# Four blocks of 256 tokens in place of five of 128 to 256, a third buffer for B*du, and part of the last block's sums on TensorE and ScalarE

## What was changed

The blocks become four of 256 tokens. `bu` has three buffers in place of two. In the last block (block 3) the LayerNorm means and variances are summed by four accumulating TensorE products each, where VectorE made a reduction first; all LayerNorms share one buffer of squares. The first sum of every run over n is now a scaled copy by ScalarE (`cy`); in block 3 every second piece, that is the second half of the tokens, is scaled by ScalarE into a small buffer `ys` (two slots, in the space of q) and added up in a PSUM bank by TensorE products with the identity (`ya`; the first of a run is `yo`, which holds that bank until the block's `fin`). `fin` and `yt` now go by four channel groups and 128 tokens. All four order lists are new.

```
-SIZES = (128, 256, 256, 256, 128)
+SIZES = (256, 256, 256, 256)
+TENSOR_Y = (3,)
+TENSOR_SUMS = 3
-NBU, NHS = 2, 4
+NBU, NHS = 3, 4
...
+def by_tensor(i, c):
+    tcs = SIZES[c] // P
+    return c in TENSOR_Y and (i % 2 == 1)
+
+
+def by_scalar(i, c):
+    return by_tensor(i, c) or i // (SIZES[c] // P) % NS == 0
...
# TensorE
                 elif s == "mean0":
-                    pe.wait_ge(s_xsum[0], 2 * c + 2)
-                    mm(psum("mean0", 0, c)[:, 0:tb], mean_w, sm0[:, 0:tb], True, True).then_inc(s_mean[0], 1)
+                    if c >= TENSOR_SUMS:
+                        pe.wait_ge(s_x[c % 4], 16 * (c // 4) + 16)
+                        for k in range(KH):
+                            m = mm(psum("mean0", 0, c)[:, 0:tb], mean_w, xx[:, c % 4, k, 0:tb], k == 0, k == KH - 1)
...
+                elif s in ("yo", "ya"):
...
+                    pe.wait_ge(s_cy, N_CY[at, c])
+                    for j in range(JG):
+                        m = mm(psum("yo", f, c)[:, j * P:(j + 1) * P], ys[:, (N_YA[at, c] - 1) % 2, j * P:(j + 1) * P], ident,
+                               n == 0 and j == 0, False)
+                    m.then_inc(s_ya, 1)
...
# VectorE
                     dve.wait_ge(s_tp, p + 1)
-                    if n == 0:
-                        dve.wait_ge(s_ct, c + 1)
-                        after(dve, s_yt, NP * (c - 1) + 2 * jg + 2)
-                        V.tensor_scalar(y, psum("tp", i, c)[:, :], ct[:, c % 2, tc, 0:1], None, ALU.mult).then_inc(s_stt, 1)
+                    if by_scalar(i - tcs, c):
+                        dve.wait_ge(s_cy, N_CY[i - tcs, c])
+                        if n > 1:
+                            dve.wait_ge(s_stt, N_ST[i, c] - 1)
                     else:
...
# ScalarE
+                elif s == "cy":
+                    tc = i % tcs
+                    jg, n, K = unit(i // tcs, c)
+                    act.wait_ge(s_tp, PIECES[c] + i + 1)
+                    act.wait_ge(s_ct, c + 1)
+                    if by_tensor(i, c):
+                        act.wait_ge(s_tyd, 4 * NB)
+                        after(act, s_ya, N_YA[i, c] - 2)
+                        y = ys[:, (N_YA[i, c] - 1) % 2, :]
...
+                    A(y, psum("tp", i, c)[:, :], ACT.Copy, scale=ct[:, c % 2, tc, n:n + 1]).then_inc(s_cy, 1)
```

More of the change, by code:

```diff
@@ new lines @@
+    tp:54/1 tp:55/3 gu:9++/2 tp:56/1 tp:57/3 down:7++
+    """,
+    """
+    mean0++/1 down:8+ tp:58-/2 tp:59-/3 g:0/0 tp:60-/2 var0++ tp:61-/2 down:9+ g:1/0 tp:62-/2 tp:63-/3 dx:2/1
+    yt:2-/2 yt:3-/3 dx:3/0 tp:0/2 tp:1/3 ffn1- mean1+/1 tp:2/2 tp:3/3 wout:0- tp:4/2 tp:5/3 wout:1- var1+ tp:6/0
+    tp:7/2 router++/3 wout:2- winx:0+/0 tp:8/1 tp:9/2 winx:1+/3 tp:10/0 tp:11/1 updelta++/2 lora++/0 experts++
+    tp:12/1 tp:13/3 wout:3- winx:2+/0 g:2/1 tp:14/2 tp:15/3 base++ tp:16/0 tp:17/1 tp:18/2 tp:19/3 winx:3+/0
@@ new lines @@
+    tp:57/1 gu:9++/2 tp:58/0 tp:59/1 g:0+/3 down:7++ tp:60/0 tp:61/1 down:8++
+    """,
+    """
+    tp:62-/0 tp:63-/1 g:1/2 yt:2-/0 yt:3-/1 tp:0/3 tp:1/2 down:9+ dx:2/0 dx:3/1 tp:2/3 tp:3/3 ffn1- tp:4/0
+    mean1+/2 tp:5/0 tp:6/3 wout:0- var1+ tp:7/0 tp:8/3 wout:1- winx:0+/0 tp:9/1 tp:10/2 winx:1+/3 tp:11/0
+    tp:12/1 tp:13/2 wout:2- tp:14/0 tp:15/1 tp:16/2 tp:17/3 wout:3- tp:18/0 tp:19/1 winx:2+/2 winx:3+/0 tp:20/1
+    tp:21/3 tp:22/1 tp:23/3 tp:24/1 tp:25/3 tp:26/1 tp:27/3 tp:28/1 tp:29/2 g:2/3 tp:30/1 tp:31/2 yt:0/0 yt:1/1
@@ new lines @@
+    tp:16/1 tp:17/3 ya:13 tp:18/1 wout:3- tp:19/0 tp:20/1 tp:21/3 ya:15 ffn1 tp:22/0 tp:23/1 ya:17 tp:24/0 ya:19
+    tp:25/3 tp:26/0 ya:21 tp:27/1 ya:23 tp:28/0 tp:29/3 ya:25 tp:30/1 ya:27 tp:31/0 g:3/3 yt:0/0 tp:32/1 ya:29
+    tp:33/3 tp:34/0 tp:35/1 ya:31 tp:36/2 tp:37/0 yo:3/3 tp:38/1 tp:39/2 ya:35 ya:37 ya:39 tp:40/0 tp:41/1
+    wout:0 tp:42/0 tp:43/1 tp:44/2 wout:1 tp:45/0 tp:46/1 tp:47/2 ya:41 ya:43 tp:48/1 tp:49/0 ya:45 tp:50/2
+    ya:47 tp:51/1 ya:49 ya:51 tp:52/0 tp:53/1 tp:54/2 tp:55/1 ya:53 ya:55 tp:56/0 tp:57/1 ya:57 tp:58/0 tp:59/1
@@ L127 @@
+    ya:59 tp:60/0 tp:61/1 ya:61 tp:62/0 tp:63/1 yt:2/0 ya:63 wout:2 wout:3
     """,
@@ L145 @@
[L145 to L149, removed]
@@ L181 @@
-    st:14 sc:18 st:15 sc:19 fin:0 fin:1 st:16 sc:20 sc:21 st:17 out- st:18 sc:22 st:19 sc:23 st:20 sc:24 st:21
-    sc:25 st:22 sc:26 st:23 sc:27 st:24 sc:28 st:25 sc:29 st:26 sc:30 st:27 sc:31 st:28 st:29 st:30 st:31 fin:2
-    fin:3 out
+    xsum0+ mean0+ sqsum0+ var0+ ab:1+ ab:2+ ab:3+ ab:4+ router+ power+ experts+ xsum0++ gu:0+ gu:1+ gu:2+ gu:3+
+    gu:4+ gu:5+ gu:6+ gu:7+ gu:8+ mean0++ gu:9+ sqsum0++ var0++ x1+ xsum1+ router++ mean1+ power++ experts++
+    """,
+    """
+    xsum0++ sqsum1 gu:0+ gu:1+ var1 gu:2+ conv:0 conv:1 conv:2 conv:3 rms gu:3+ gu:4+ dt_c:0 gu:5+ dt_c:1 g:0
@@ new lines @@
+    st:30 st:31 sc:38 gu:4++ fin:0 fin:1 sc:39 sc:40 st:34 gu:5++ st:35 st:36 st:37 st:38 st:39 sc:41 sc:42
+    st:40 st:41 g:3 sc:43 sc:44 st:42 st:43 sc:45 sc:46 sc:47 st:44 st:45 gu:6++ rms+ st:46 st:47 sc:48 sc:49
+    sc:50 sc:51 sc:52 st:48 st:49 sc:53 st:50 st:51 gu:7++ st:52 st:53 dt_c:0+ sc:54 sc:55 gu:8++ st:54 st:55
+    sc:56 sc:57 gu:9++ st:56 st:57 sc:58 sc:59
+    """,
+    """
+    mean0++ dt_c:1 sc:60- st:58- st:59- sc:61- sc:62- st:60- g:0 sc:63- st:61- sc:0 x1+ var0++ xsum1+ st:62-
@@ new lines @@
+    st:63- g:1 fin:2- fin:3- sc:1 sc:2 sc:3 sc:4 dt_c:2 sc:5 mean1+ st:2 st:3 sc:6 sqsum1+ st:4 st:5 dt_c:3 sc:7
+    sc:8 st:6 st:7 var1+ router++ sc:9 sc:10 sc:11 st:8 st:9 sc:12 st:10 st:11 sc:13 sc:14 power++ experts++
+    st:12 st:13 out- sc:15 sc:16 sc:17 st:14 st:15 g:2 sc:18 sc:19 st:16 st:17 st:18 st:19 sc:20 sc:21 sc:22
+    gu:0++ st:20 st:21 sc:23 sc:24 g:3 st:22 st:23 sc:25 sc:26 st:24 st:25 gu:1++ sc:27 sc:28 gu:2++ sc:29 sc:30
+    st:26 st:27 st:28 sc:31 st:29 sc:32 gu:3++ sc:33 st:30 st:31 sc:34 sc:35 fin:0 fin:1 sc:36 sc:37 sc:38 sc:39
@@ new lines @@
+    sc:40 sc:41 st:34 st:35 sc:42 sc:43 st:36 st:37 sc:44 st:38 st:39 sc:45 gu:4++ st:40 st:41 sc:46 sc:47
+    gu:5++ sc:48 st:42 sc:49 st:43 st:44 rms+ sc:50 st:45 st:46 gu:6++ sc:51 sc:52 st:47 st:48 sc:53 st:49 st:50
+    dt_c:0+ st:51 sc:54 st:52 st:53 sc:55 sc:56 gu:7++ st:54 st:55 dt_c:1+ sc:57 sc:58 st:56 st:57 gu:8++ sc:59
+    sc:60 st:58 st:59 gu:9++ sc:61 sc:62 g:0+ sc:63 st:60 st:61
+    """,
+    """
+    sc:0 st:62- st:63- sc:1 sc:2 g:1 fin:2- fin:3- sc:3 sc:4 x1+ st:2 sc:5 sc:6 sc:7 dt_c:2 sc:8 sc:9 st:3 sc:10
@@ new lines @@
+    st:4 sc:11 mean1+ st:5 st:6 sc:12 sc:13 st:7 st:8 var1+ dt_c:3 sc:14 sc:15 st:9 st:10 sc:16 sc:17 st:11
+    st:12 st:13 sc:18 sc:19 sc:20 st:14 st:15 st:16 st:17 sc:21 sc:22 st:18 st:19 out- sc:23 sc:24 sc:25 sc:26
+    st:20 st:21 sc:27 st:22 st:23 sc:28 st:24 st:25 sc:29 st:26 st:27 sc:30 st:28 st:29 sc:31 sc:32 sc:33 st:30
+    st:31 g:2 fin:0 fin:1 sc:34 sc:35 g:3 sc:36 sc:37 st:34 sc:38 sc:39 st:35 sc:40 st:36 st:37 st:38 st:39 g:0+
+    sc:41 sc:42 sc:43 g:1+ st:40 st:41 st:42 st:43 sc:44 sc:45 sc:46 st:44 sc:47 sc:48 sc:49 st:45 st:46 sc:50
@@ new lines @@
+    rms+ st:47 st:48 sc:51 st:49 sc:52 st:50 st:51 sc:53 sc:54 dt_c:0+ st:52 st:53 sc:55 sc:56 st:54 st:55 sc:57
+    sc:58 st:56 st:57 dt_c:1+ sc:59 sc:60 st:58 sc:61 st:59 sc:62 st:60 st:61 sc:63
+    """,
+    """
+    sc:0 st:62- st:63- sc:1 fin:2- fin:3- sc:2 sc:3 sc:4 g:2 st:2 sc:5 dt_c:2 sc:6 sc:7 sc:8 sc:9 st:4 sc:10
+    sc:11 st:6 st:8 st:10 sc:12 sc:13 sc:14 st:12 sc:15 sc:16 sc:17 st:14 dt_c:3 sc:18 sc:19 st:16 sc:20 st:18
+    sc:21 sc:22 out- st:20 sc:23 sc:24 sc:25 sc:26 sc:27 sc:28 st:22 sc:29 st:24 sc:30 st:26 sc:31 sc:32 st:28
@@ L184 @@
+    sc:33 st:30 sc:34 sc:35 sc:36 g:3 fin:0 sc:37 sc:38 fin:1 st:34 sc:39 st:36 sc:40 st:38 sc:41 sc:42 sc:43
+    st:40 sc:44 sc:45 sc:46 st:42 sc:47 st:44 sc:48 sc:49 st:46 sc:50 sc:51 st:48 sc:52 st:50 sc:53 sc:54 sc:55
+    st:52 sc:56 st:54 sc:57 sc:58 st:56 sc:59 sc:60 st:58 sc:61 sc:62 st:60 sc:63 st:62 fin:2 fin:3 out
     """,
@@ new lines @@
+    gu:3 bc:0- bc:1- bc:2- bc:3- gu:4 dt_a:0- dt_c:0- gu:5 dt_a:1- dt_c:1- g:0- exp:0- exp:1- gu:6 exp:2- gu:7
+    exp:3- exp:4- save:0- exp:5- save:1- exp:6- cy:0- exp:7- save:2- mean0+ exp:8- gu:8 cy:1- exp:9- var0+ gu:9
+    exp:10- exp:11- save:3- save:4- g:1- updelta+ experts+ power+ dt_a:2- dt_c:2- exp:12- exp:13- save:5-
+    dt_a:3- dt_c:3- mean1 exp:14- var1 exp:15- save:6- exp:16- exp:17- save:7- exp:18- winx:0 exp:19- exp:20-
+    gu:0+ exp:21- save:8- exp:22- save:9- tap:0 winx:1 exp:23- exp:24- save:10- tap:1 exp:25- exp:26- save:11-
@@ new lines @@
+    csilu:0 exp:27- exp:28- save:12- exp:29- save:13- exp:30- winx:2 exp:31- save:14- csilu:1 exp:32- tap:2
+    exp:33- winx:3 exp:34- exp:35- save:15- save:16- gu:1+ exp:36- exp:37- save:17- gu:2+ exp:38- exp:39-
+    save:18- gu:3+ csilu:2 tap:3 g:2- exp:40- gu:4+ cy:32- cy:33- exp:41- exp:42- save:19- gu:5+ csilu:3 exp:43-
+    save:20- exp:44- g:3- exp:45- exp:46- wx save:21- exp:47- save:22- exp:48- exp:49- rms save:23- gu:6+ bw
```

(190 more changed lines are left out.)

229 lines of the change are left out of this document (60 added, 169 removed).

## The program it belongs to

```
xn = layernorm(x)
x  = x + L0_attn(xn) + L0_ffn(xn)      # gate/up/down products, a power series, experts
xn = layernorm(x)
x  = x + L1_attn(xn) + L1_ffn(xn)

# L1_attn: 1024 channels, 16 states each
xc, gate = split(xn @ W_in.T);  u = silu(conv4(xc))
ts, B, C = split(u @ W_x.T), each rms-normed;  dt = softplus(ts @ W_dt.T + b_dt)
state[t] = state[t-1] * exp(dt[t] * A) + dt[t] * u[t] * B[t]       # per channel and state n
y[t]     = sum over n of state[t] * C[t, n]
out      = ((y + u * D) * silu(gate)) @ W_out.T
```

## Baseline

| | before |
|---|---|
| median of 3 runs | 825.75 us |
| the profiled execution's own time | 825.72 us |
| its span in the profile | 823.9 us |
| TensorE matmul busy | 731.1 us (89%), 4310 instructions |
| TensorE weight load busy | 647.9 us (79%) |
| VectorE busy | 635.7 us (77%) |
| ScalarE busy | 546.3 us (66%) |
| GpSimd busy | 563.7 us (68%) |
| moved by DMA | 108.64 MB, mean 132 GB/s |
| first scan starts, last scan starts | 172.6 us, 806.8 us |

### Profiler output for the unedited kernel

The page is one execution under the profiler, slowest core; times in us unless marked ns, Lnnn a source line. Parts: engine busy times, 40 slices in busy tenths (PEclk is TensorE's granted clock), DMA queues, the critical chain, the costliest instruction groups (busy, mean ns, idle before and its releaser), DMA issues. The chain is left out here.

```text
span 823.9 us, 14514 instructions
## 1 busy us (share of the span) xinstructions
PE 731.1 (89%) x4310; PEld 647.9 (79%) x4310; DVE 635.7 (77%) x889; ACT 546.3 (66%) x1486; POOL 563.7 (68%) x542
## 2 busy tenths in 40 slices
PE   2999999999899999999999899989588967758975
PEld 1998898788788889889888789988377856647874
DVE  3235251457687899977989988888999999998994
ACT  1232172378978767996786477987787689677760
POOL 0010021268976868899879776999899979998981
PEclk9999999989999999999999999999789998879996
DMA  9775454443214643344534315443514211223200
GB/s 229 257 263 191 153 179 179 142 167 141 89 65 154 206 141 117 126 155 141 180 103 129 116 53 186 159 153 117 182 51 142 77 53 52 78 77 129 95 35 14
DMA packets 47271, 108.64 MB, mean 132 GB/s; under 512 B 5377, under 2 KB 15945, under 8 KB 47193
## 3 DMA queue, kind: packets, MB, share of 16 engines
q1 hardware_dynamic: 36297, 95.28, 34.0%
q10 hardware_dynamic: 10896, 12.42, 5.2%
HBM read 105.53 MB, written 2.16 MB: 131 GB/s over the span
## 5 line engine op out<-in xcount | busy, mean ns | idle before, releaser
L1241 POOL TENSOR_TENSOR bu<-du,Bb 128x1024 f32<-128x1024 f32 (+1 forms) x160 | 308.3, 1929 | 50.5 <-DVE hs L950 47.7
L950 DVE TENSOR_TENSOR_SCAN hs<-dA,bu 128x512 f32<-128x512 f32 x256 | 303.4, 1212 | 32.8 <-ACT dA L1149 8.4
L1149 ACT ACTIVATE dA<-dt,negA 128x255 f32<-128x255 f32 (+1 forms) x640 | 243.4, 421 | 99.2 <-DVE hs L950 97.6
L593 PE MATMUL fr<-xn,ring 128*128 128x256 f32 (+1 forms) x1240 | 232.7, 345 | 15.1 <-DMA ring<-chunks 5.9
L593 PEld LDWEIGHTS fr<-xn,ring 128*128 128x128 f32 x1240 | 201.2, 196 | 36.6 <-DVE yacc L965 6.1
L596 PE MATMUL fr<-cst,hs 128*128 128x128 f32 x1024 | 154.1, 294 | 41.3 <-DVE yacc L965 24.0
L965 DVE SCALAR_TENSOR_TENSOR yacc<-fr,ct,yacc 128x512 f32<-128x512 f32 x240 | 170.0, 738 | 12.5 <-PE fr L596 11.5
L596 PEld LDWEIGHTS fr<-cst,hs 128*128 128x128 f32 x1024 | 126.5, 151 | 64.1 <-DVE yacc L965 33.4
L1177 POOL TENSOR_TENSOR h<-h,sig 128x256 f32<-128x256 f32 (+1 forms) x50 | 30.9, 620 | 128.6 <-ACT sig L998 119.8
L593 PE MATMUL acc<-h,down_sb 128*128 128x256 f32 (+1 forms) x400 | 76.5, 338 | 1.6 <-POOL h L1177 0.9
L593 PEld LDWEIGHTS acc<-h,down_sb 128*128 128x128 f32 x400 | 63.8, 191 | 7.8 <-POOL h L1177 1.1
(11 more groups left out here) (113 smaller groups left out, 875.8 us busy)
## 6 DMA issues: line engine op xcount, KB each, us to landing
ring<-chunks SPq DMA_DIRECT2D x110, 512.0 KB, 4.1
down_sb<-down_w SPq DMA_DIRECT2D x50, 256.0 KB, 3.5
gate_sb<-gate_w SPq DMA_DIRECT2D x40, 256.0 KB, 3.0
ring<-res SPq DMA_DIRECT2D x15, 512.0 KB, 3.5
Bb<-bcast ACTq DMA_DIRECT2D x12, 512.0 KB, 5.0
ring<-res SPq DMA_DIRECT2D x15, 256.0 KB, 3.5
Bb<-bcast ACTq DMA_DIRECT2D x8, 256.0 KB, 3.9
xx<-x_t ACTq DMA_DIRECT2D x3, 512.0 KB, 10.2
```

Of the source, the lines that this page charges most:

```text
L593: return nc.tensor.matmul(out, w, x, start=start, stop=stop, skip_group_check=True)
L950: V.tensor_tensor_scan(hs[:, K % NHS, cols], dA[p % 2][:, :], bu[:, K % NBU, cols], 0.0, ALU.mult, ALU.add).then_inc(s_scan, 1)
L1149: m = A(dA[p % 2][:, d * tb + 1:(d + 1) * tb], dt[:, j, 1:tb], ACT.Exp, scale=negA[:, j, n:n + 1])
L1241: TT(b, du[:, jg * JG:(jg + 1) * JG, 0:tb], Bb[:, n:n + 1, 0:tb].to_broadcast([P, JG, tb]), ALU.mult).then_inc(s_bu, 1)
```

## On the chip

New time over old: 0.9748, so faster.

| | before | after |
|---|---|---|
| median | 826.74 us (824.9 to 828.18, 4 runs) | 805.92 us (804.44 to 807.39, 4 runs) |
| ratio, 95% interval | | 0.9748 [0.9726, 0.9771] |
| span of the profile | 823.9 us | 803.2 us |
| TensorE matmul busy | 731.1 us | 744.3 us |
| VectorE busy | 635.7 us | 589.6 us |

A forecast was written before the change was run, and what follows sets the result against it. TensorE was taken to bind mid-kernel and set the last block's start at 668 us, then VectorE to need 104 us, then a 22 us tail: 794, with a few for clock drops and TensorE sharing 797 us, range 776 to 820.

The forecast's parts named there:

- TensorE at about 749 us: Whole kernel: TensorE's work, 731 us before, ends near 749 us after cheaper weight loads, identity products and sums.
- VectorE at about 590: Whole kernel: VectorE loses 34 us of sums and about 10 us of one block's costs, from 636 to about 590.
- merged weight loads: TensorE, merged 128-token blocks: a pair of products becomes 31 ns cheaper, about 19 us over some 600 pairs.
- The identity products: TensorE, new y path: 128 plain products by the identity, two instructions each, add 33 us.
- the LayerNorm sums: TensorE: the sums add about 4 us of work.
- The step that failed: Before the last block's first scan: TensorE's work, about 648 us plus 20 idle, sets that start at 668 us.
- 104 us: Last block: VectorE needs 78 us of scans and 22 of sums, with finals 104 us.
- The tail: After the last scan: 16 us before, 6.3 of it last output products, now twice as wide, so 22 us.
- The way to the other side: First scan some 30 us later; if VectorE and TensorE delay each other, last block starts near 705, total 832; slower 0.13.
- The third buffer: GpSimd: three bu buffers take some waits out of its 2.37 us products; no total gain was given.

## Looking back

### Why the prediction was right in its time and wrong in one step of its reason

The forecast was 797 us with a range of 776 to 820 and a chance of 0.80 for faster; the kernel went from 826.74 to 805.92 us, ratio 0.9748 [0.9726, 0.9771].

**The main cause.** The gain is the y split of the merged last block: every second piece is scaled by ScalarE and added up by TensorE, which takes half of that block's sums off VectorE. With the split alone undone and the last block's lists refitted, the kernel took 826.9 us, ratio to before 0.9992 [0.9971, 1.0013]: the last block went from 108.2 to 128.4 us and its tail from 18.3 to 20.9, and nothing else moved by more than 1.2 us. VectorE was busy 116.5 us of that block without the split and 100.4 with it. The split costs 34.6 us of identity products on TensorE and 21.6 us of scaled copies on ScalarE, and both had room there: without the split TensorE was idle for 36 and ScalarE for 59 of the block's 128.4 us. TensorE's clock was 0.79 in the last block without the split and 0.97 with it.

**The busy times.** The forecast had TensorE at about 749 us and VectorE at about 590; they are 744.3 and 589.6. Term by term (busy time of the groups, which overlap in part): the products that multiply by weights, of 128 and 256 columns, took 585.1 us before and 567.3 now, 17.8 less, where the forecast took about 19 off for the merged weight loads. The identity products took 34.6 (33 forecast), and the LayerNorm sums 3.6 more (4 forecast). Not forecast were the transposes: as many as before, 1024, but 143.4 us in place of 154.1; with the split undone they took 153.0.

**The step that failed: TensorE's work sets the start of the last block.** The forecast gave TensorE 648 us of work and 20 us of idle time ahead of the last block, 668 together, and with it took the merge's cheaper products as part of the gain. The last block began at 676.7 us. TensorE had been busy for 632.8 of them, 15 us less than forecast, and idle for 43.9, 24 more: that the start was only 9 us off is in part luck. In the third block TensorE idled 25 of 142.5 us, and GpSimd was busy 132 of them; in the chain of work that ended last GpSimd holds 54.6 of the 78.3 us before the last block's first scan, TensorE 3.4. With GpSimd's convolution adds and clamps for the last block cut to four tokens (17 us of GpSimd work left out), the third block took 136.2 us instead of 142.5 and the kernel 798.89 us: there GpSimd binds, with VectorE close behind (126 us), not TensorE. The forecast left GpSimd's own work out of its sum. The run gave back 7 us, most of the 9 by which the forecast fell short.

**Without the split the merge gained nothing that shows.** It makes TensorE's products 17.8 us cheaper, and its first scan came 25 us later (197.5 against 172.6). The two kernels reach token 768 within about 3 us of each other (676.7 against an estimate of 680, half way between the scan starts of two old blocks); where the 17.8 us went is not shown. With the split undone, merge, third buffer and TensorE's LayerNorm sums stand together at 0.9992 of before; no run prices one of these three alone in the new kernel with lists that fit it. The Trainium skill, "Perfetto Trace Analysis", section "Optimizing Tensor Performance", has larger matmuls as more efficient than smaller ones; the trace agrees for the price of one (129 ns at 128 columns, 227 at 256), and the end did not follow.

**But the merge may be what lets the split pay.** With the split put into the old blocks the kernel took 836.52 us, 1.0109 [1.0064, 1.0154] of before: VectorE lost 8.8 us in the last 128-token block, and the block grew from 62.5 to 68.2 us with TensorE busy 63.0. TensorE had 52.7 us of work in the 62.5 before, and the identity products add 17.8. In the merged kernel the last block without the split left TensorE 36 of 128.4 us idle. The lists of that run were fitted by hand to an order made for something else, so this stays a strong hint.

**The last block and the tail.** 104 us were forecast for the last block from 78 of VectorE's scans and 22 of its sums; it took 108.2, with VectorE busy 100.4. TensorE is as full there (101.7), and the chain that ended last runs through it for 83.8 of the 108.2 us, against 30.0 of 128.4 with the split undone: after the split TensorE is the next bound. The tail was forecast at 22 us and took 18.3. The forecast doubled the 6.3 us of the last output products because they became twice as wide; but these 6.3 us ran at a clock of 0.61, and at 0.99 the wider ones took 7.19. The two misses, 4 us each, cancel by luck.

**The way to the other side.** The rival was that the late first scan would delay the last block to 705 us, for 832 us in all. The first scan was 25 us late, near the 30 it named, but the delay had been made up by the second block's first scan (365.0 us against an estimate of 369 for the same token before, half way between two scan starts): TensorE was full and at full clock from the start on (183.0 of the first 197.5 us), so what it did before the first scan was work it did not have to do later.

**The third buffer.** The forecast took it as a small help, and in the old blocks with the split, whose lists were made for two, it took about 3 us off (836.52 to 833.23 us, intervals overlapping). Taking it out of the new kernel, with its list hardly changed, cost 132 us against the new kernel (938.09), because GpSimd's list then stands 186.6 us before products whose buffer is not free. What it is worth in the new kernel with a list made for two is not shown.

### What to carry to other kernels

Cut the span where each block's first scan (or what stands for it) starts, and ask of each stretch which engine is full; a saving of work on an engine that is full in the middle of the kernel can vanish where another one is full at the end. In a last block, where no later block's products fill TensorE, move sums from a full VectorE to TensorE and ScalarE, if they have the room: in the last 256 tokens the 30 sums of 0.74 us saved paid for 34.6 us of matmuls, in a last block of 128 tokens the same exchange did not pay (836.52 us). In a kernel with hand-made lists, undoing one part without refitting its lists prices the misfit and not the part: 842.57 us became 826.9 when the last block's lists were refitted.
